# Spline coefficients made once for all tiles, the first cell unmasked, the store issued by the sync engine

**Trace summary.** One profiled execution on the slowest core, in us unless ns is written; L12 is line 12 of the kernel. 1 busy time (PEld: TensorE's weight loads), 2 busy tenths in 40 slices (PEclk: granted clock), 3 DMA queues, 4 the chain that ended last, 5 costly groups with the idle time before them and its releaser, 6 DMA issues. The chain is left out here.

```text
span 4896.9 us, 79258 instructions
## 1 busy us (share of the span) xinstructions
PE 4000.5 (82%) x23175; PEld 2477.9 (51%) x23175; DVE 2754.1 (56%) x8262; ACT 2243.4 (46%) x5399; POOL 1146.0 (23%) x1644
## 2 busy tenths in 40 slices
PE   7999995788885999889999999983277777488595
PEld 4555552333333555446666666651266666256353
DVE  0566665344433222446666666646399999265464
ACT  2565553233443333244454454533277777144242
POOL 0333330100002600612222222210411111400635
PEclk8999997687876999889999999996699999698797
DMA  3300000222210211210000000001111111100233
GB/s 111 130 0 0 0 0 0 50 52 50 56 26 16 82 35 35 68 49 1 1 1 1 1 1 1 1 11 34 42 49 49 48 48 45 44 1 1 82 87 91
DMA packets 258520, 171.58 MB, mean 35 GB/s; under 512 B 126529, under 2 KB 237555, under 8 KB 257139
## 3 DMA queue, kind: packets, MB, share of 16 engines
q1 hardware_dynamic: 221410, 113.04, 8.2%
q0 software_dynamic: 20736, 48.07, 3.3%
q10 hardware_dynamic: 16128, 7.35, 0.5%
HBM read 110.89 MB, written 73.71 MB: 38 GB/s over the span
## 5 line engine op out<-in xcount | busy, mean ns | idle before, releaser
L2625 ACT ACTIVATE spl_line<-spl_hn,spl_dicept,spl_dslope 128x128 f32<-128x128 f32 x1008 | 399.9, 480 | 89.3 <-ACT spl_y L2613 58.0
L2584 PE MATMUL psum<-spl_table,spl_part 128*128 128x128 f32 x3584 | 420.4, 276 | 0.0
L2584 PEld LDWEIGHTS psum<-spl_table,spl_part 128*128 128x128 f32 x3584 | 411.1, 193 | 0.2 <-issue 0.2
L2680 DVE SCALAR_TENSOR_TENSOR spl_part<-spl_hn,spl_line 128x128 f32<-128x128 f32 x1792 | 371.1, 283 | 0.1
L1803 PE MATMUL psum<-at_both 128*128 128x128 f32 (+2 forms) x1536 | 329.7, 358 | 0.2 <-DVE at_bent L1924 0.2
L1096 DVE TENSOR_REDUCE at_qk<-psum 128x2 f32<-128x742 f32 x192 | 178.5, 931 | 266.4 <-PE psum L958 265.3
L438 POOL TENSOR_SCALAR at_probs<-at_probs,at_inverse 128x371 f32<-128x371 f32 x384 | 218.9, 589 | 394.4 <-DVE at_inverse L594 394.4
L1947 POOL TENSOR_SCALAR at_probs<-at_probs,at_inverse 128x128 f32<-128x128 f32 (+2 forms) x384 | 193.9, 517 | 468.0 <-DVE at_inverse L1911 460.3
L1803 PEld LDWEIGHTS psum<-at_both 128*128 128x128 f32 x1536 | 246.0, 190 | 111.0 <-issue 56.1
L555 ACT ACTIVATE at_probs<-at_probs,at_negmax 128x371 f32<-128x371 f32 x384 | 228.8, 597 | 157.5 <-DVE at_negmax L583 157.5
L1840 ACT ACTIVATE at_both<-psum 128x256 f32<-128x256 f32 (+2 forms) x192 | 114.6, 597 | 403.1 <-DVE at_both L1889 403.1
(11 more groups left out here) (404 smaller groups left out, 8792.7 us busy)
## 6 DMA issues: line engine op xcount, KB each, us to landing
ex_xs<-part_x SPq DMA_DIRECT2D x240, 64.0 KB, 1.9
part_y<-ex_y SPq DMA_DIRECT2D x240, 64.0 KB
flat_qkv<-at_tok SPq DMA_DIRECT2D x48, 256.0 KB, 2.0
at_flat<-flat_qkv SPq DMA_DIRECT2D x96, 100.0 KB, 2.4
part_x<-in_zeros SPq DMA_DIRECT2D x17, 512.0 KB, 11.5
sorted_x<-in_zeros SPq DMA_DIRECT2D x14, 512.0 KB, 26.1
spl_xs<-sorted_x SPq DMA_DIRECT2D x112, 64.0 KB, 1.7
sorted_y<-spl_y ACTq DMA_DIRECT2D x112, 64.0 KB, 1.5
```

What stands on the lines that cost most here:

```text
L2584: mm = nc.tensor.matmul(Y[k % 2][:, 0:P], part[:, k % 2, g, :], table[:, k, P:2 * P], start=(at == 0), stop=(at == GRID - 1))
L2625: nc.scalar.activation(line[:, k % 2, g, :], hn[:, k % 2, :], ACT.Identity, scale=dslope[:, k % 2, g:g + 1], bias=dicept[:, k % 2, g:g + 1 ...
L2680: nc.vector.scalar_tensor_tensor(out=part[:, j, g, :], in0=hn[:, j, :], scalar=g / GRID, in1=line[:, j, g, :], op0=ALU.is_ge, op1=ALU.mult ...
```

**Starting point.**

| what | value |
|---|---|
| device time, median of 3 runs | 4902.63 us (4899.17 to 4907.45) |
| the profiled execution: its own time, and its span | 4898.67 us, 4896.9 us |
| granted TensorE clock, whole span | 0.903 |
| busy over the span: PE, DVE, ACT, POOL | 4000.5, 2754.1, 2243.4, 1146.0 us |
| from 3521 to 4170 us (the spline stage), 649 us: PE, DVE, ACT, POOL busy | 468.69, 636.41, 479.87, 104.10 us |
| the same stretch: granted clock | 0.99 |
| in one block of it: ACT copy of the transposed tokens; PE hidden matmul; ACT sigmoid; ACT scaling | 0.25; 0.49; 0.28; 0.36 us |
| POOL's gather of the tile rows, one | 0.95 us |
| the normalisations "ln3b" and "ln4": start | about 1458 and 1484 us |

**Reference program.**

```python
def _L2_ffn_ref(x, gamma, beta, Wd, spline_bases, spline_slopes, Wu, scale):
...
    h = jnp.einsum('nd,nhd->nh', xf, Wd[tidx])
    hn = jax.nn.sigmoid(h)
    idx = jnp.clip((hn * GRID).astype(jnp.int32), 0, GRID - 1)      # GRID = 16
    base = jnp.take_along_axis(spline_bases[tidx], idx[..., None], axis=-1)[..., 0]
    slope = jnp.take_along_axis(spline_slopes[tidx], idx[..., None], axis=-1)[..., 0]
    local_pos = hn * GRID - idx.astype(h.dtype)
    hs = base + slope * local_pos
    y = jnp.einsum('nh,ndh->nd', hs, Wu[tidx]) * scale[tidx][:, None]
    return x + y.reshape(B, S, D)
...
h = h + _L1_attn_ref(_layernorm(h, axis=-1), ...)
h = h + _L1_ffn_ref(_layernorm(h, axis=-1), ...)
h = h + _L2_attn_ref(_layernorm(h, axis=-1), ...)
h = h + _L2_ffn_ref(_layernorm(h, axis=-1), ...)
```

**Patch.**

1. The coefficients (slope and intercept differences) of all 64 tiles are made once: the bases and slopes are loaded beside the normalisation "ln3b", seven VectorE operations go between the steps of the normalisation "ln4", and the sync engine stores the result to DRAM as `coef_rows`; "ln4" ends after that store. In the spline stage GpSimd gathers a block's coefficients with a second indirect DMA, and VectorE's seven operations for each block are gone.
2. Cell 0, whose mask is always true, isn't masked: ScalarE writes its line directly where the matmul reads it, so VectorE makes 15 masked products, and its matmul comes last of the sixteen.
3. The sync engine issues the stores of the results.
4. ScalarE's copy of the next block's transposed tokens comes after its fourth line.

New semaphores, the DRAM tensor `coef_rows` (8192 rows of 32 floats) and the earlier load of `minus_g` are left out below.

```diff
@@ -132,7 +132,7 @@
 LN_EXP_SET = "natural_log_exp_and_others"
-def norm_stage(nc, chip, name, src, dst, gamma=None, beta=None, add_to=None, centre=None, average=None):
+def norm_stage(nc, chip, name, src, dst, gamma=None, beta=None, add_to=None, centre=None, average=None, on_sync=None, between=None):
     with ExitStack() as ctx:
         sb, sem = open_stage(nc, ctx, name)
@@ -149,6 +149,10 @@
         shifted = sem("shifted")
         block = ctx.enter_context(nc.Block())
         cen, var = chip.pairs[0:3], chip.pairs[3]
+        if on_sync is not None:
+            @block.sync
+            def _(sp):
+                on_sync(sp)
         minus_mean = chip.centre if centre is None else centre
         mean_of = chip.average if average is None else average
@@ -206,6 +210,8 @@
         def _(dve):
             for n in range(N):
                 cols = slice(n * W, (n + 1) * W)
+                if between is not None:
+                    between(dve, n)
                 dve.wait_ge(rooted, n + 1)
                 part = dst[:, cols].rearrange("p (k c) -> p k c", k=2)
                 root = rstd[:, n % 2, :].rearrange("p (k c) -> p k c", k=2)
@@ -2495,10 +2501,7 @@
         table = sb("table", [P, R, ROW])
         xsT = sb("xsT", [P, 2, P])
         hn = sb("hn", [P, 2, P])
-        slope = sb("slope", [P, 2, GRID])
-        icept = sb("icept", [P, 2, GRID])
-        dslope = sb("dslope", [P, 2, GRID])
-        dicept = sb("dicept", [P, 2, GRID])
+        coef = sb("coef", [P, R, 2 * GRID])
         line = sb("line", [P, 2, GRID, P])
         part = sb("part", [P, 2, GRID, P])
         y = sb("y", [P, R, P])
@@ -2518,30 +2520,44 @@
         block = ctx.enter_context(nc.Block())
         TB, H, Y = chip.bank[0], chip.bank[1], chip.bank[2:4]
         LOOPS = NBLK // R
-        CO = 4
-        BASE, SLOPE, SCL = 2 * P, 2 * P + GRID, 2 * P + 2 * GRID
+        CELLS = GRID - 1
+        SCL = 2 * P + 2 * GRID
         NACT = 9
-        ORDER = list(range(NACT, GRID)) + list(range(NACT))
+        ORDER = list(range(NACT, GRID)) + list(range(1, NACT))
         @block.sync
         def _(sp):
             for k in range(R):
                 sp.dma_start(xs[:, k, :], chip.sorted_x[k * P:(k + 1) * P, :]).then_inc(xs_in[k], 16)
+            def store(i, k):
+                n = R * i + k
+                sp.wait_ge(y_kept, n + 3)
+                sp.dma_start(chip.sorted_y[bass.ds(n * P, P), :], y[:, k, :]).then_inc(stored[k], 16)
             with sp.Fori(0, LOOPS - 1) as i:
                 for k in range(R):
                     sp.wait_ge(turned, R * i + k + 1)
                     sp.dma_start(xs[:, k, :], chip.sorted_x[bass.ds((R * i + R + k) * P, P), :]).then_inc(xs_in[k], 16)
+                    store(i, k)
+            for k in range(R):
+                store(LOOPS - 1, k)
+            for k in range(R):
+                sp.wait_ge(stored[k], 16 * LOOPS + 16)
         @block.gpsimd
         def _(pool):
+            pool.wait_ge(chip.spl_kept, 16)
             for n in range(NBLK):
                 if n >= R:
                     pool.wait_ge(y_kept, n - R + 3)
                 nc.gpsimd.indirect_dma_start(
                     table[:, n % R, :], None, dram["tile_rows"],
                     bass.IndirectOffsetOnAxis(ap=chip.table_row[:, n:n + 1], axis=0)).then_inc(table_in[n % R], 16)
+                nc.gpsimd.indirect_dma_start(
+                    coef[:, n % R, :], None, chip.coef_rows,
+                    bass.IndirectOffsetOnAxis(ap=chip.table_row[:, n:n + 1], axis=0)).then_inc(table_in[n % R], 16)
         def ahead(i, k):
@@ -2568,7 +2584,7 @@
                 pe.wait_ge(xs_in[k], 16 * i + 16)
                 pe.wait_ge(xsT_ready, n + 1)
                 nc.tensor.transpose(TB[:, 0:P], xs[:, k, :], chip.ident[:, :]).then_inc(turned, 1)
-                pe.wait_ge(table_in[k], 16 * i + 16)
+                pe.wait_ge(table_in[k], 32 * i + 32)
                 pe.wait_ge(xsT_ready, n + 2)
                 pe.wait_ge(hn_ready, n + 1)
                 nc.tensor.matmul(H[:, 0:P], table[:, k, 0:P], xsT[:, k % 2, :]).then_inc(h_done, 1)
@@ -2580,10 +2596,12 @@
                         hidden(*ahead(i, k))
                     pe.wait_ge(y_kept, n + 1)
                     for at, g in enumerate(ORDER):
-                        pe.wait_ge(part_done, GRID * n + at + 1 + 2 * GRID)
-                        mm = nc.tensor.matmul(Y[k % 2][:, 0:P], part[:, k % 2, g, :], table[:, k, P:2 * P],
-                                              start=(at == 0), stop=(at == GRID - 1))
-                    mm.then_inc(y_done, 1)
+                        pe.wait_ge(part_done, CELLS * n + at + 1 + 2 * CELLS)
+                        nc.tensor.matmul(Y[k % 2][:, 0:P], part[:, k % 2, g, :], table[:, k, P:2 * P],
+                                         start=(at == 0), stop=False)
+                    pe.wait_ge(line_done, NACT * n + 1)
+                    nc.tensor.matmul(Y[k % 2][:, 0:P], part[:, k % 2, 0, :], table[:, k, P:2 * P], start=False,
+                                     stop=True).then_inc(y_done, 1)
             hidden(0, 0)
             over_rings(pe, ring)
@@ -2596,82 +2614,64 @@
             for k in range(R):
                 act.sem_inc(stored[k], 16)
+            def keep_input(i, k):
+                act.wait_ge(turned, R * i + k + 1)
+                nc.scalar.activation(xsT[:, k % 2, :], TB[:, 0:P], ACT.Copy).then_inc(xsT_ready, 1)
             def hidden(i, k):
                 n = R * i + k
-                act.wait_ge(turned, n + 1)
-                nc.scalar.activation(xsT[:, k % 2, :], TB[:, 0:P], ACT.Copy).then_inc(xsT_ready, 1)
                 act.wait_ge(h_done, n + 1)
-                act.wait_ge(part_done, GRID * n + GRID)
+                act.wait_ge(part_done, CELLS * n + CELLS)
                 nc.scalar.activation(hn[:, k % 2, :], H[:, 0:P], ACT.Sigmoid).then_inc(hn_ready, 1)
-            def store(i, k):
+            def scale_result(i, k):
                 n = R * i + k
                 act.wait_ge(y_done, n + 3)
                 act.wait_ge(stored[k], 16 * i + 16)
                 nc.scalar.activation(y[:, k, :], Y[k % 2][:, 0:P], ACT.Copy,
                                      scale=table[:, k, SCL:SCL + 1]).then_inc(y_kept, 1)
-                act.wait_ge(y_kept, n + 3)
-                act.dma_start(chip.sorted_y[bass.ds(n * P, P), :], y[:, k, :]).then_inc(stored[k], 16)
             def ring(i, kind):
                 for k in range(R):
                     n = R * i + k
-                    act.wait_ge(coef, CO * n + CO)
+                    act.wait_ge(table_in[k], 32 * i + 32)
                     act.wait_ge(hn_ready, n + 2)
-                    act.wait_ge(part_done, GRID * n + GRID)
+                    act.wait_ge(y_done, n + 1)
+                    act.wait_ge(part_done, CELLS * n + CELLS)
                     for g in range(NACT):
-                        nc.scalar.activation(line[:, k % 2, g, :], hn[:, k % 2, :], ACT.Identity,
-                                             scale=dslope[:, k % 2, g:g + 1],
-                                             bias=dicept[:, k % 2, g:g + 1]).then_inc(line_done, 1)
+                        if g == NACT // 2 and there(k, kind):
+                            keep_input(*ahead(i, k))
+                        to = part if g == 0 else line
+                        nc.scalar.activation(to[:, k % 2, g, :], hn[:, k % 2, :], ACT.Identity,
+                                             scale=coef[:, k, g:g + 1],
+                                             bias=coef[:, k, GRID + g:GRID + g + 1]).then_inc(line_done, 1)
                     if there(k, kind):
                         hidden(*ahead(i, k))
                     if k > 0:
-                        store(i, k - 1)
+                        scale_result(i, k - 1)
                     elif kind != "first":
-                        store(i - 1, R - 1)
+                        scale_result(i - 1, R - 1)
+            keep_input(0, 0)
             hidden(0, 0)
             over_rings(act, ring)
-            store(LOOPS - 1, R - 1)
-            for k in range(R):
-                act.wait_ge(stored[k], 16 * LOOPS + 16)
+            scale_result(LOOPS - 1, R - 1)
             act.preload_act_table(ACT.Exp)
         @block.vector
         def _(dve):
-            dve.sem_inc(part_done, 2 * GRID)
-            def coefficients(i, k):
-                n, j = R * i + k, k % 2
-                dve.wait_ge(table_in[k], 16 * i + 16)
-                nc.vector.tensor_scalar(slope[:, j, :], table[:, k, SLOPE:SLOPE + GRID], float(GRID), None,
-                                        ALU.mult).then_inc(coef, 1)
-                nc.vector.tensor_tensor(icept[:, j, :], table[:, k, SLOPE:SLOPE + GRID], chip.minus_g[:, :],
-                                        ALU.mult).then_inc(coef, 1)
-                dve.wait_ge(coef, CO * n + 2)
```

(65 more changed lines are left out.)

**After the run.** The edit saved 1.6% of the run time.

| | before | after |
|---|---|---|
| device time, median of 4 runs | 4905.04 us (4899.17 to 4908.37) | 4824.74 us (4823.52 to 4832.10) |
| ratio, 95% interval | | 0.9841 (0.9824 to 0.9858) |
| profiled execution, span | 4896.9 us | 4822.8 us |
| granted TensorE clock, whole span | 0.903 | 0.901 |
| granted TensorE clock, from 3530 to 4085 us (the spline stage) | 1.00 | 1.00 |

The time fell by 80.3 us, 1.6%. The profiled executions differ by 74.1 us. In the stage 111 distances at 0.732 us are 81.3 us; the storing of the coefficients takes 6.7 us of it back at the end of "ln4", and from the stage's start to the first block's lines it is 0.9 us longer (5.89 in place of 5.02 us), as the first hidden matmul now waits for the gather of the coefficients (2.38 us of waiting in place of 1.57). The rest is small and of either sign.

What follows compares the result with a forecast made beforehand. The prediction took VectorE to bound the spline stage: 112 blocks at 0.77 us save 86 us and 17 us are given back, so 4902.6 - 86 + 17 = 4834 us, 4808 to 4868 eight times in ten.

Steps and rivals of the forecast that it cites:

- VectorE bounds the stage, 98% busy; one block 5.70 us: Spline stage: VectorE busy 636 of 649 us; a block is lines 1.80, coefficients 0.67, sixteen masked products 3.23 us.
- ScalarE's need in its final form, 4.4 us: Spline block after the change: nine lines, copy, sigmoid and scaling, about 4.4 us, without the DMA issue.
- Coefficients (0.67 us) and one product (0.20) go: Spline block on VectorE: the change takes out the coefficients, 0.67 us, and one masked product, 0.20 of 3.23 us.
- About 0.1 us comes back as the wait for VectorE's own last line: Ahead of the masks: the coefficients covered this wait; about 0.1 us of it returns, so VectorE needs about 4.93 us a block.
- The copy among the lines and the store on the sync engine keep ScalarE and TensorE below VectorE: Spline block: TensorE about 4.6 us with the copy brought forward, ScalarE about 4.4 without the DMA issue; neither overtakes VectorE.
- The small work beside the normalisations gives back 17 us: Around the normalisations: 15 us for the storing, an estimate, and 2 us for operations and a longer start.
- the 29 ns for a piece: Storing the coefficients: 8192 pieces of 128 bytes at 29 ns each, 512 on each engine, 15 us.
- pieces one after the other, 5255 us: Coefficient transfers: small pieces don't spread over the engines, 238 us each, about 440 us added, 5255 us; slower given 0.04.
- TensorE or its clock at 5.1 us a block, 4855 us: Spline stage, a milder miss: TensorE or its clock sets the pace at 5.1 us a block, 4855 us; no separate chance given.

**Why the prediction came out right, and what it missed.**

The main cause: a block of the spline stage went from 5.75 to 5.02 us, 81 us over the stage, since the VectorE work (seven small operations and one of sixteen masked products) and the ScalarE work on the block's chain were cut together. Each half alone is worth next to nothing: with VectorE's half alone the kernel took 1.0021 of the time before (9.5 us more), with ScalarE's half alone 0.9983 (8 us less), with both 0.9841.

- **VectorE bounds the stage, 98% busy; one block 5.70 us.** True of three blocks in four, and incomplete. In the fourth, at the loop's edge, VectorE waited for ScalarE's sigmoid and the distance was 5.92 us. With VectorE relieved and ScalarE's queue as before, ScalarE went from sigmoid to sigmoid in 5.64 us inside the loop and in 6.01 at its edge, 5.775 on the mean: a second limit, as high as the 5.753 us of the kernel before, on an engine busy only 74% of the stretch. The prediction read ScalarE's need in its final form, 4.4 us, and didn't read what it had been. With VectorE as the only limit, its sum gives the same 4834 us for VectorE's half alone, where 4914 were measured. The Trainium skill, Perfetto Trace Analysis, Identifying the Most-Contended Engine, takes the engine with the highest occupancy as the one to optimize first; here that engine was indeed a limit, and relieving it alone gave nothing.
- **Coefficients (0.67 us) and one product (0.20) go.** Both right. With the product put back alone, a block went from 5.02 to 5.22 us and the kernel to 4846.5 us.
- **About 0.1 us comes back as the wait for VectorE's own last line.** The mechanism was right; the size was 0.18 us. With three of ScalarE's cells masked first, so that they cover the wait, a block took 4.83 us and the kernel 4804.1 us. In the changed kernel the group of lines ends 1.88 us after its start and the first mask begins at 1.98. That agrees with the Trainium skill, Perfetto Trace Analysis, Per-engine timelines: an instruction's recorded end is the acknowledged write, and the semaphore's update becomes visible only after it. So 4.93 us were forecast and 5.02 measured. Against a block of 5.70 us before, that saves 0.68; as the block before was 5.75 on the mean, it saved 0.73. That the two misses offset each other by half (81 us for the 86 forecast) is luck.
- **The copy among the lines and the store on the sync engine keep ScalarE and TensorE below VectorE.** As a sum that was right: nothing overtook VectorE, TensorE followed even at 4.83 us, and the granted clock in the stage was 1.00, the level of 2.4 GHz, before and after. But moving the store wasn't needed once the copy was moved: with the store back on ScalarE the kernel took 4826.4 us. With the copy back behind the nine lines instead, the blocks of the profiled execution were 5.02 us too and it took 4827.5 us, but its other executions took 4839 to 4842, and why is open. With both back the block is 5.64 us and more. The copy behind the lines adds a wait of 0.66 us for the hidden matmul to ScalarE's chain; the store makes it 1.06 us from the scaling to the next line in place of 0.25, and 1.44 at the loop's edge.
- **The small work beside the normalisations gives back 17 us: 15 for the store, 2 for the rest.** It gave back 7.6: the next stage starts 7.0 us after the last product of "ln4", where it was 0.3, and the first block's lines come 0.9 us later. The mis-sized term is the 29 ns for a piece, a mean over other, partly larger, packets of the whole kernel (113.04 MB in 221410 packets, 510 bytes each on the mean). Here the 128-byte pieces took 13 ns each on 16 engines, and the transfer 8.6 us. The seven operations fell into VectorE's idle time, as forecast.
- **The rivals: pieces one after the other, 5255 us; TensorE or its clock at 5.1 us a block, 4855 us.** Neither occurred: the loading took 8.7 us and the storing 8.6, and in the changed kernel TensorE waits for VectorE's first mask in nearly every block. By the prediction's own terms the two would be 5257 and 4852 us, which changes nothing.

The forecast of 4834 us was 9 us high. Of its terms, what is given back was 9 us too high and the saving in the blocks 5 us too high, which offset each other in part. The other 5 us are no term: they lie within the spread of the executions (the kernel before took 4899 to 4908 us, and the sum starts at 4902.6).

**What to carry to other kernels.**

When one engine is 98% busy in a stage, still add up the chain of the next one, waits and issues included, in the form that it has before the change: the gain of relieving the first ends at that chain, whatever the second's busy share is. An irregular block (here one in four, with a wait of 0.16 us for another engine) was the sign in this trace that a second limit is near. When filler work between a write and its reader on the same engine goes, put other ready work there, or part of the gain stays in the wait.

**What the runs showed of the hardware that was not expected.**

GpSimd's gathers become long beside VectorE's masked products. In the kernel before, one took 0.96 us on the mean, and they were issued behind the masks, which had just ended. In the changed kernel the gather of the tile rows, issued 2.19 us after the first mask, took 1.76 us, and in the kernel with the masks in another order the gather of the coefficients, issued 0.69 us after the first mask, took 3.24 us. Two more kernels fit in between: with cell 0 masked again a gather issued 1.98 us after the first mask took 2.17 us, and with ScalarE's half of the change alone one issued 1.51 us after it took 2.64. Whenever they were issued, these four end about 0.9 us after VectorE's next lines have begun (4034.74 to 4035.65, 4006.45 to 4007.35). The recorded spans of GpSimd are rough, but where a second gather follows at once it begins 0.30 us after the recorded end, so the delay is real and not only in the record. The timeline of the changed kernel:

```profile
4033.89 1.76 POOL L2555 DMA_INDIRECT spl_table<-in_tile_rows,table_row  x1 [1.98 <-ACT spl_y L2633]
...
4035.95 0.98 POOL L2558 DMA_INDIRECT spl_coef<-coef_rows,table_row  x1 [0.30 <-issue]
```

In the kernel with the copy put back a gather of 1.51 us ends so as well, but the one before it, issued 1.05 us after the first mask, takes only 1.08 us, in the middle of the masks (which begin at 4000.11 and last 3.12 us). So it isn't every masked product that holds GpSimd up:

```profile
4001.16 1.08 POOL L2555 DMA_INDIRECT spl_table<-in_tile_rows,table_row  x1 [2.13 <-ACT spl_y L2634]
4002.54 1.51 POOL L2558 DMA_INDIRECT spl_coef<-coef_rows,table_row  x1 [0.30 <-issue]
```

The Trainium skill, SBUF — State Buffer, Who interferes with whom, has VectorE and GpSimd share a pair of ports under an exclusive lock, and a VectorE instruction with two SBUF inputs contend with a GpSimd instruction that reads SBUF. The masked product has two such inputs (`spl_hn` and `spl_line`), and the gather takes its row numbers from SBUF. Most of these spans look like that, the one of 1.08 us doesn't, and no run here isolates it. In the changed kernel the longer gathers cost nothing, since GpSimd still idles 1.98 us a block. With the block at 4.83 us its two gathers (3.24 and 0.98 us) and the gaps of 0.30 us behind them fill the block, so the second gather made for the coefficients may be the next limit; no run tests that.
